# Third and fourth graph layers as dense bf16 products with a matrix of edge counts

### Which function is being tuned?

```python
edge_index = jnp.stack([src, dst])
x = _layernorm(x + _L0_gnn_ref(x, edge_index, edge_attr_64, ...))   # GAT: softmax-weighted sum over edges
x = _layernorm(x + _L1_gnn_ref(x, edge_attr_128, edge_index, ...))  # CFConv: sum of xn[dst] * filter(edge) at src
x = _layernorm(x + _L2_gnn_ref(x, edge_index, W, b))                # GCN
x = _layernorm(x + _L3_gnn_ref(x, edge_index, W1, b1, W2, b2))      # GIN
# _L2_gnn_ref
    h = x @ W.T
    deg = segment_sum(ones, dst) ; dinv = rsqrt(deg)                # edges and one loop a node
    out = segment_sum(h[src] * dinv[src] * dinv[dst], dst) + b
# _L3_gnn_ref
    agg = segment_sum(x[src], dst)
    out = relu((agg + x) @ W1 + b1) @ W2 + b2
```

### Which lines change?

While the second layer's pass runs, the matrix of edge counts is built in bf16 and written to DRAM: 25 windows of 256 destinations times 50 blocks of 128 sources, 82 MB. For that the first list's places are sorted into 1250 buckets (window, source block) of at most 128 edges. For each pair of buckets ScalarE compares the edge's place in the sorted list with the first places of all 256 rows (a sign), VectorE makes a one-hot matrix of the source, scaled by 0.5 and by -0.5, and TensorE adds up the two products, whose difference is 1 where an edge lies in a row. The sums are copied to bf16 and stored in chunks of five pairs. The bucket sizes come from a histogram of blocks at the start of the kernel, by 800 bf16 products, in place of the counts of edges below each block. A second body of the kernel stays for unsorted edges or a bucket of over 128; a register decides which of the two runs.

The third and fourth layers then have no gathers. The node rows lie in SBUF in three bf16 parts (high, middle, low), 384 columns a block; for each window the matrix's blocks are read from DRAM in units of 25 source blocks, four units deep, and multiplied with the parts. VectorE adds the three parts and normalizes. The ten idle products a tick go with the passes. The fourth layer's first window waits for the third layer's windows one by one.

The core of the diff (much of the rest is the old body, indented into `rest(dense)`):

```diff
+def pairs_by(tick):
+    return min(max((tick - FIRST_PAIRS) * PAIRS // (TICKS - FIRST_PAIRS), 0), PAIRS)
...
+# PAIRS = 625, CHUNK = 5, PAIR_RING = 3, UNIT_SB = 25, UNIT_BUFS = 4, WN = 256, NW = 25, NB = 49
+# vector
+                def pair_turn(j):
+                    if j < PAIRS:
+                        if j >= PAIR_RING:
+                            e.wait_ge(pair_done, j - PAIR_RING + 1)
+                        for k in range(4):
+                            q = 2 * j + k // 2
+                            ins = e.tensor_scalar(pair_src[:, j % PAIR_RING, k, :], iota_b, edge_src[:, q:q + 1],
+                                                  (0.5, -0.5)[k % 2], ALU.is_equal, ALU.mult)
+                        ins.then_inc(pair_hot, 1)
+                    n = j - 2
+                    if n >= 0 and n % 2 == 1:
+                        e.wait_ge(pair_done, n + 1)
...
+                        e.tensor_copy(staged[n // CHUNK % 2][:, 2 * (n % CHUNK):2 * (n % CHUNK) + 2, :],
+                                      pair_bank[n % 2][:, :].rearrange("p (k d) -> p k d", k=2)).then_inc(pair_kept_v, 1)
...
+                        finish(done, added)
+                        if layer == "cf" and dense:
+                            for j in pairs_at(done):
+                                pair_turn(j)
...
+                def dense_part(w):
+                    e.wait_ge(units_done, 2 * (w + 1))
+                    for k, b in enumerate(unit_blocks(w % NW)):
+                        ins = e.tensor_reduce(dense_sum[w % 2][:, k, :],
+                                              bank[2 * (w % 2) + k][:, 0:3 * D].rearrange("p (k d) -> p d k", k=3),
+                                              AX.X, ALU.add)
+                    ins.then_inc(dense_taken, 1)
...
+            for q in range(HQ):
...
+                for b in range(NB):
+                    e.tensor_scalar(hist_s[q % 2][:, b, :], block_of["src"][:, q * HC:(q + 1) * HC], float(b), None,
+                                    ALU.is_equal)
+                for b in range(ACT_HIST, NB + 1):
+                    ins = e.tensor_scalar(hist_t[q % 2][:, b, :], block_of["dst"][:, q * HC:(q + 1) * HC], b - 0.5, 0.5,
+                                          ALU.is_ge, ALU.subtract)
...
+# scalar
+                        for k in range(2):
+                            q = 2 * j + k
+                            ins = e.activation(pair_sign[:, j % PAIR_RING, k, :], row_start[w % ROWS_DEEP][:, :], ACT.Sign,
+                                               scale=-1.0, bias=edge_at[:, q:q + 1])
+                        ins.then_inc(pair_signed, 1)
...
+# tensor
+                    for k in range(2):
+                        to = pair_bank[j % 2][:, k * WN:(k + 1) * WN]
+                        e.matmul(to, pair_src[:, j % PAIR_RING, 2 * k, :], pair_sign[:, j % PAIR_RING, k, 0:WN],
+                                 start=True, stop=False)
+                        ins = e.matmul(to, pair_src[:, j % PAIR_RING, 2 * k + 1, :],
+                                       pair_sign[:, j % PAIR_RING, k, 1:WN + 1], start=False, stop=(pair != w))
...
+                def dense_layers():
...
+                    for w in range(2 * NW):
+                        layer, n = w // NW, w % NW
+                        if w > 1:
+                            e.wait_ge(dense_taken, w - 1)
+                        for h in range(2):
+                            u = 2 * w + h
+                            e.wait_ge(unit_in[u % UNIT_BUFS], unit_value(u))
+                            for at in range(UNIT_SB * h, min(UNIT_SB * (h + 1), NB)):
+                                if layer == 1 and n == 0 and at % 2 == 0:
+                                    e.wait_ge(parts_made, at // 2 + 1)
+                                if layer == 1 and n and at in (12, 24, 37):
+                                    dense_tail(n - 1, (12, 24, 37).index(at))
+                                for k in range(len(unit_blocks(n))):
+                                    ins = e.matmul(bank[2 * (w % 2) + k][:, 0:3 * D],
+                                                   units[u % UNIT_BUFS][:, at - UNIT_SB * h, k * P:(k + 1) * P],
+                                                   node_parts[layer][:, at, :], start=(at == 0), stop=(at == NB - 1))
+                            ins.then_inc(units_done, 1)
...
-                plain_layer("gcn", TICKS, no_finish, busy_work)
-                plain_layer("gin", 2 * TICKS, finish_fourth)
+                if dense:
+                    dense_layers()
+                    return
+                plain_layer("gcn", TICKS, no_finish, busy_work)
+                plain_layer("gin", 2 * TICKS, finish_fourth)
+# gpsimd
+                if dense:
...
+                    for g in range(BG):
+                        gather(bucket_keys[:, g * P:(g + 1) * P], sorted_keys[1].rearrange("(n o) -> n o", o=1),
+                               bucket_index[:, g:g + 1], buckets_in)
+# sync
+                        e.dma_start(adjacency[w, :, at:at + CHUNK * 2 * WN],
+                                    staged[c % 2][:, :, :].rearrange("p s d -> p (s d)")).then_inc(pairs_out[c % 2], 16)
...
+                    e.wait_ge(plain_product, TICKS)
+                    for u in range(2 * UNITS):
...
+                        e.dma_start(units[u % UNIT_BUFS][:, 0:n, :].rearrange("p s d -> p (s d)"),
+                                    adjacency[w, :, lo * WN:(lo + n) * WN]).then_inc(unit_in[u % UNIT_BUFS], 16)
```

More of the change, by code:

```diff
@@ L28 @@
 NO_NODE = 7000
+EP = 125
+EF = E // EP
+HQ = 4
+HC = EF // HQ
+ACT_HIST = 24
+NW = -(-NB // 2)
+WN = 2 * P
+SBS = 2 * NW
+BUCKETS = NW * SBS
+BG = 10
+BP = BUCKETS // BG
+PLACE_BITS = 17
+FAR_ROW = float(PLACES - 1)
+PAIRS = NW * NW
+FIRST_PAIRS = 8
+CHUNK = 5
+A_CHUNKS = PAIRS // CHUNK
+ROWS_DEEP = 2
+PAIR_RING = 3
+UNIT_SB = 25
+UNITS = 2 * NW
+UNIT_BUFS = 4
+assert EP * EF == E and HQ * HC == EF and BP * BG == BUCKETS and BP <= P
 SRC_BITS, EID_BITS = 13, 17
@@ L140, in background_turns, with pairs_at, kept_by, unit_blocks @@
     return (1, 1 + (t % 5 == 0))
+def pairs_by(tick):
+    return min(max((tick - FIRST_PAIRS) * PAIRS // (TICKS - FIRST_PAIRS), 0), PAIRS)
+def pairs_at(tick):
+    last = TICKS - 1
+    return range(pairs_by(tick), pairs_by(tick + 1) + (2 if tick == last else 0)) if tick <= last else range(0)
+def kept_by(chunk):
+    n = CHUNK * (chunk + 1)
+    return (n + 1) // 2, n // 2
+def unit_blocks(n):
+    return [b for b in (2 * n, 2 * n + 1) if b < NB]
 def build_program(nc, A, out):
@@ new lines, in build_program @@
+        pair_sign = pick[0][:, 0:PAIR_RING * (WN + 1)].bitcast(BF16).rearrange("p (n k m) -> p n k m", n=PAIR_RING, k=2)
+        part_left = [t[:, :] for t in (mats["L1_gnn_Wn"], mats["L1_gnn_We1"], mats["L1_gnn_We2"], rows["L0_gnn_bias"])]
+        below_diag = mats["L0_gnn_W"]
+        iota_b = rows["L0_gnn_att_src"][:, 0:P // 2].bitcast(BF16)
+        ident_b = rows["L0_gnn_att_src"][:, P // 2:P].bitcast(BF16)
+        taken[0] = 0
+        node_parts.append(part([P, NB, 3 * D], BF16))
+        dense_sum = [part([P, 2, D]) for _ in range(2)]
@@ new lines, in build_program @@
+        dense_res = [part([P, 2, D]) for _ in range(2)]
+        dense_rest = part([P, 2, D])
+        dense_turned = [part([P, 2 * D]) for _ in range(2)]
+        dense_relu = [part([P, 2 * D]) for _ in range(2)]
+        assert taken[0] <= before_ring - NB * 3 * D // 2
+        unit_words = UNIT_SB * WN // 2
+        units = [arena[:, before_ring + k * unit_words:before_ring + (k + 1) * unit_words].bitcast(BF16)
+                 .rearrange("p (s d) -> p s d", s=UNIT_SB) for k in range(2)]
+        assert 2 * unit_words <= RING * (D + 2) and 2 * unit_words <= (NB + 1) * (D + 2)
@@ L306, in build_program @@
+        acc_flat = acc[:, :, :].rearrange("p b d -> p (b d)")
+        units += [acc_flat[:, k * unit_words:(k + 1) * unit_words].bitcast(BF16).rearrange("p (s d) -> p s d", s=UNIT_SB)
+                  for k in range(2)]
         taken[0] = before_ring
@@ L623, in vector @@
[L623 to L636, removed]
@@ L1178, in put_in_order @@
                 flat_order, flat_src = (t.rearrange("(o s) -> o s", o=1) for t in (edge_order, sorted_src))
-                regs = [e.register(f"edge_reg{k}").__enter__() for k in range(32)]
+                regs = edge_regs
                 e.wait_ge(order_made, 2)
@@ new lines, in rest @@
+                        ins.then_inc(table_done, 1)
+                run(table_of_steps)
+                e.wait_ge(selfs_made, 1)
+                e.wait_ge(gcn_w_kept, 1)
+                e.transpose(bank[0][0:NB + 1, 0:P], dst_part[:, :], ident[:, :])
+                e.transpose(bank[0][0:NB + 1, P:2 * P], self_logit[:, :], ident[:, :]).then_inc(selfs_turned, 1)
+                half = SW // 2
+                e.wait_ge(selfs_kept, 1)
+                e.wait_ge(win_taken, 4)
+                for a in range(2):
+                    for q in range(2):
```

(108 more changed lines are left out.)

2639 lines of the change are left out of this document (1496 added, 1143 removed).

### What did one profiled run look like?

One profiled execution on the slowest core, in us unless ns is written; L12 is line 12 of the kernel. 1 busy time (PEld: TensorE's weight loads), 2 busy tenths in 40 slices (PEclk: granted clock), 3 DMA queues, 4 the chain that ended last, 5 costly groups with the idle time before them and its releaser, 6 DMA issues.

```text
span 4981.0 us, 60078 instructions
## 1 busy us (share of the span) xinstructions
PE 2874.8 (58%) x15993; PEld 2194.9 (44%) x15993; DVE 2732.7 (55%) x8720; ACT 1093.8 (22%) x2627; POOL 3422.9 (69%) x3625
## 2 busy tenths in 40 slices
PE   2677777778566644444444466666666444444444
PEld 2565666666465534343333333333333333333333
DVE  6899888888789943334343333333333333333333
ACT  3786666667400001000000100000000000000000
POOL 1777766767333377777777577777777677777776
PEclk8999999989699955555555599999999655555555
DMA  5766655667199922222222122222222122222221
GB/s 117 184 160 155 145 141 144 147 150 168 38 298 327 329 72 53 56 55 56 54 56 54 43 55 55 57 55 57 56 55 57 50 54 57 54 56 55 55 57 49
DMA packets 459000, 490.22 MB, mean 98 GB/s; under 512 B 87499, under 2 KB 361119, under 8 KB 458662
## 3 DMA queue, kind: packets, MB, share of 16 engines
q0 software_dynamic: 127744, 288.26, 22.1%
q1 hardware_dynamic: 266472, 167.00, 12.6%
q10 hardware_dynamic: 64446, 31.07, 2.2%
HBM read 359.41 MB, written 126.58 MB: 98 GB/s over the span
## 4 chain that ended last, share of the span: by engine, by line
DVE 33%; PE 27%; issue 22%; DVEq 6%; DMA 5%; ACT 3%; POOL 2%; ACTq 1%; SPq 0%; POOLq 0%
PE bank L1783 21%; DVE acc L994 14%; DVE arena L1037 5%; DMA message_table<-arena 4%; DVEq L769 3%; DVE acc L880 3%; DVEq L766 2%; POOL arena L1806 2%; DVE arena L461 2%; DVE arena L776 1%; PE bank L1633 1%; DVE arena L460 1%; DVE arena L1122 1%; PE bank L1768 1%; PE bank L1615 1%
## 5 line engine op out<-in xcount | busy, mean ns | idle before, releaser
L1806 POOL DMA_INDIRECT arena<-node_table,pick x1664 | 1585.8, 953 | 552.0 <-issue 506.7
L1783 PE MATMUL bank<-arena 128*128 128x128 f32 x4992 | 1051.2, 377 | 1510.4 <-DVE arena L1037 882.8
L994 DVE TENSOR_TENSOR acc<-acc,bank 128x128 f32 x2496 | 720.6, 289 | 1954.6 <-PE bank L1783 1661.7
L1783 PEld LDWEIGHTS bank<-arena 128*128 128x128 f32 x4992 | 913.4, 274 | 1737.5 <-DVE arena L1037 1025.9
L1806 POOL DMA_INDIRECT arena<-gat_table,pick x832 | 863.1, 1037 | 346.2 <-issue 245.1
L1806 POOL DMA_INDIRECT arena<-message_table,pick x832 | 811.7, 976 | 256.1 <-issue 252.6
L1768 PE MATMUL bank<-arena,ones_b 128*128 128x512 bf16 x2080 | 495.4, 385 | 0.0
L1037 DVE TENSOR_TENSOR arena<-iota_free,local 128x512 f32<-128x512 f32 x624 | 428.7, 687 | 0.5
L1696 PE MATMUL bank<-arena 128*128 x1664 | 255.8, 309 | 122.5 <-DVE arena L1122 80.6
L880 DVE SCALAR_TENSOR_TENSOR acc<-acc,arena,bank 128x129 f32 x832 | 287.0, 345 | 51.2 <-issue 22.7
L1376 ACT ACTIVATE rstd<-moments,eps_col 128x4 f32<-128x4 f32 (+2 forms) x39 | 11.6, 297 | 1358.0 <-DVE moments L1013 1358.0
(11 more groups left out here) (268 smaller groups left out, 3537.3 us busy)
## 6 DMA issues: line engine op xcount, KB each, us to landing
message_table<-arena POOLq DMA_DIRECT2D x208, 256.0 KB, 5.4
filter_table<-arena SPq DMA_DIRECT2D x196, 256.0 KB, 3.4
xt<-edge_cols SPq DMA_DIRECT2D x131, 256.0 KB
arena<-filter_table SPq DMA_DIRECT2D x416, 64.0 KB
arena<-filter_table ACTq DMA_DIRECT2D x416, 64.0 KB
arena<-node_table,pick POOLq DMA_INDIRECT x1664
arena<-edge_cols SPq DMA_DIRECT2D x65, 256.0 KB
arena<-gat_table,pick POOLq DMA_INDIRECT x832
```

The costliest lines, as they stand in the source:

```text
L994: e.tensor_tensor(a, a, banks[t % len(banks)][:, s * P:(s + 1) * P], ALU.add).then_inc(sums, 1)
L1783: ins = e.matmul(banks[n % depth][:, s * P:(s + 1) * P], hots[n % depth][:, s, :], gathered[:, slot(n, s), 0:D], start=True, stop=True)
L1806: e.indirect_dma_start(out=dst, out_offset=None, in_=table, in_offset=bass.IndirectOffsetOnAxis(ap=index, axis=0)).then_inc(done, 16)
```

### What were the times without the change?

| what | value |
|---|---|
| time, median of 3 runs | 4977.58 us (4965.56 to 4982.45) |
| span of the profiled execution | 4981.0 us |
| TensorE products busy | 2874.8 us (58%) |
| TensorE weight loads busy | 2194.9 us (44%) |
| VectorE busy | 2732.7 us (55%) |
| ScalarE busy | 1093.8 us (22%) |
| GpSimd busy | 3422.9 us (69%) |
| GpSimd gathers from the node tables | 1664, 1585.8 us busy |
| GpSimd gathers from the message table | 832, 811.7 us busy |
| chain that ended last, by engine | DVE 33%, PE 27%, issue 22% |

### What happened to the run time?

New time over old: 0.906, so faster.

The changed kernel takes 4506.27 us (4503.67 to 4508.92) where the kernel before took 4974.06 us: a ratio of 0.906, interval 0.9045 to 0.9075. It is 468 us faster; 1044 us were forecast (4974 to 3930), and 4506 lies outside the range of 3790 to 4160.

What follows compares the result with a forecast made beforehand. It took GpSimd's gathers to pace the passes and TensorE the dense products replacing two of them. Terms: 4978 - 2140 + 890 + 130 + 50 + 20 = 3928 us; predicted 3930 us, range 3790 to 4160.

Steps and rivals of the forecast that it cites:

- The mechanism of the gain: Third and fourth layers: two gather-paced passes, 2140 us, go; dense products and filling, 890 us, come.
- the two removed passes: Third and fourth passes, paced by GpSimd's gathers: 2140 us removed, all on the path that ends last.
- the dense products in their place: End of the kernel: 4802 bf16 products of 384 columns, 179 ns each, 860 us, paced by TensorE.
- filling: Dense phase: filling, the border between the layers and the last window add 30 us.
- The additions ahead: Before the second pass: histogram 50 us net, bucket gathers and turns in the message stage 20 us.
- The histogram at the start: Kernel start: 800 small products and 300 comparisons, less about 39 us of ScalarE counting, 50 us net.
- the bucket work in the message stage: Message stage: bucket gathers and turns add 20 us.
- the building beside the second pass: Second pass: VectorE 4.6 us a tick against 5.1 us of gathers, almost hidden; 130 us for in-order waits.
- its slower case: Second pass doubles (+1050) through held-up gathers and turns, dense products at lower clock (+860): 5700 us; slower 0.02.

Runs made afterwards that it cites:

- The best kernel: Changed kernel with products one tick ahead of the pairs, all evictions on ScalarE and two bf16 parts (low part left out): 3639.78 us, ratio 0.7315.
- the building alone: Changed kernel with all 625 pairs built after the second pass's last tick; the stretch after the pass, about 650 us; kernel 4380.82 us.

### Why was the prediction wrong?

**The mechanism of the gain was right.** The forecast put the two removed passes at 2140 us and the dense products in their place at 860 us and 30 us of filling. The removed stretch measured 2127 us, the dense phase 823 us. TensorE paces it at a granted clock of 1.00: 4802 products of 384 columns in 804 us, 167.5 ns each, where 179 ns were taken from the idle products of the old third layer, which ran at about 0.95. With 256 columns in place of 384, the low part left out, the phase took 567 us.

**The additions ahead were right.** The histogram at the start was put at 50 us and measured 53; the bucket work in the message stage was put at 20 us and measured 4.

**The step that failed is the building beside the second pass.** The forecast added up VectorE's work (4.6 us a tick), compared it with the 5.1 us that the gathers take, called it almost hidden and put 130 us on waits. It measured 773 us: the pass went from 1098 to 1870 us. The load was a little undersized: VectorE was busy for 1048 us of the pass, 5.0 us a tick, which leaves hardly any room in 5.1 us. No row stood behind the price of a small comparison: with evictions at 0.585 us the 4.6 us leave about 0.14 us for each, and they took 0.185 us. The load came out 0.4 us a tick larger, under 100 us in all; the gathers still took 955 ns each. What was missed is the order of the queues, which the diff shows. TensorE's queue has the f32 products of tick n+1 behind the pairs of tick n; those need comparisons and bank evictions that VectorE makes in the same round as the sums of tick n and after them; and the next round's sums need the products of tick n+1. So the two engines take turns: VectorE stood 678 us waiting for the products, TensorE 694 us waiting for VectorE, and GpSimd 716 us for free buffers to gather into.

The forecast did name engines that take turns, in its slower case: a pass twice as long (+1050 us), because comparisons and stores hold up the gathers, and dense products at the lower clock (+860 us). The turns came, at +773 us; the gathers were not slowed and the dense products ran at 1.00. In the forecast itself the turns were given part of 130 us.

**Main cause, shown:** issuing the products one tick ahead of the pairs and of the tick's finishing work, with every instruction the same, brought the pass from 1870 to 1324 us and the kernel from 4506 to 3961 us. This is 546 of the missing 643 us. That kernel lies 31 us from the forecast of 3930, in part by luck: its pass is still 226 us longer than before, where 130 were put, and the third and fourth layers (54 us better than forecast) and the additions ahead (14 us) make up for most of it.

The Trainium skill (TensorE: Matmul & The Clock Gate, Part 2: What happens when you issue a matmul) says that matmuls stay in program order and only weight loads are pulled ahead. The trace agrees in the round looked at: TensorE stood idle for 4.42 us before a pair, and no f32 product of the next tick was run in that time.

**A second cause, inside the first: the clock.** TensorE, idle once in each tick, was granted 0.65 in the pass, nearer to the lower of its two levels (1.2 and 2.4 GHz). Six idle products a tick, in the original order, raised it to 0.86 and took 122 us off, although they add work. This share and that of the order overlap; the order alone raised the clock too (0.78 with the products one tick ahead), so they must not be added.

**What was no cause.** Storing the matrix twice, 82 MB more, cost 11 us: the stores were off the path. The number of comparisons mattered in part: half of them left out took 105 us off in the original order, about half of the 205 us that VectorE saved.

**The rest of the load.** With the turns gone VectorE's load counts: it is busy for 1042 of 1420 us with the products three ticks ahead, and handing its 312 evictions to ScalarE took another 139 us off. With the products one tick ahead the same move took only 63 us off the pass (1324 to 1261 us), so VectorE sets the pace there in part at most. The comparisons are 128 wide and cost 185 ns each at their closest (461 us for 2500), while a 128x512 f32 instruction, with four times the columns, takes 686 ns. The Trainium skill (VectorE: DVE Perf Modes, "The TRN2 errata") says that SBUF sources pay a fixed latency in each instruction and advises tiles of 512 elements or more; the trace neither confirms nor denies it, since that wide instruction is of another kind and type, and a quarter of its length, 172 ns, is near the narrow one's cost. A bf16 comparison 200 wide against a constant, at the start of the kernel, costs 123 ns (24.1 us for 196), less than these of 128 against a value for each partition, so the width is not what makes them dear. No run here tried wide comparisons.

**What stays open.** The best kernel's pass is 1261 us, still 163 us longer than a pass with nothing beside it. Which of ScalarE (860 of 1180 us busy in it), VectorE (827) or the gathers (821) holds it was not tried. Nor was it tried to move the products ahead of the pairs alone, with the finishing work left in front.

### What carries over to other kernels?

Work put beside a loop was hidden here only once it stood behind, in each engine's queue, the work that the next round needs; write down for each engine which round its instruction serves, and check that no product of round n+1 stands behind something that needs the end of round n. Comparing busy time with the free time of the pacing engine is not enough: here no engine was over 57% busy and the loop was 70% longer, and doing the same work after the loop was faster (4381 us) than beside it (4506 us). Then try the distance in steps: one tick ahead (3961 us) beat three (4063 us), where TensorE waited 214 us for one-hots made in the same round, and 21 us with one.

### What did the runs show of the hardware?

In the pass of the changed kernel TensorE, busy for 965 of 1860 us and idle once in every tick, had a granted clock of 0.65; six idle products a tick in that idle time raised it to 0.86 and were worth 122 us, since its products lie on the chain. In the old third layer, whose pace the gathers set, the clock was 0.95 with ten idle products a tick, and 0.54 and 0.56 in its neighbours without them; from first gather to the next pass it took 1056 us, they 1098 and 1071 us. The three passes finish different work and no run took the idle products out, so what they were worth there is not shown. ScalarE's 128x512 eviction shows 572 to 578 ns beside the pass, but 1019 ns on average when ScalarE is never idle (the building alone), where one eviction and four signs together take 2.07 us: on a full engine such lengths overlap and can't be added up. Loads of 12,800 bytes a partition moved 282 GB/s beside TensorE at 0.99 of its clock, and it was busy for 554 of 560 us.
